# The second input chunk is issued after the first has landed

## What was changed

SyncE issues the load of chunk 0, waits on its semaphore until it has landed, and then issues chunks 1 to 3 and everything behind them in the same order as before.

```diff
-            for k in range(KC):
+            sp.dma_start(xw[:, 0, :, :], xw_t[:, 0, :, :]).then_inc(xw_in[0], 16)
+
+            sp.wait_ge(xw_in[0], 16)
+            for k in range(1, KC):
                 sp.dma_start(xw[:, k, :, :], xw_t[:, k, :, :]).then_inc(xw_in[k], 16)
             sp.dma_start(agbe[:, :], agbe_t).then_inc(agbe_in, 16)
             sp.dma_start(sf[:, :], small_f).then_inc(sf_in, 16)
```

## The program it belongs to

```python
# x: (8, 128, 512) f32; W: (512, 512); A: (8, 16, 512); B: (8, 512, 16)
base = x @ W.T
logits = x @ Wr.T + 5.0 * one_hot(language_ids)      # 8 experts
topw, topi = top_k(logits, 2)
gates = sum(one_hot(topi) * softmax(topw))
h = einsum('btd,erd->bter', x, A)
y = x + base + 2.0 * einsum('bter,bte,eor->bto', h, gates, B)

W1 = weight + einsum('i,ijk->jk', scale * wscale, wq) + dot(scale, wzp)   # wq: (8, 512, 512) int32
b1 = bias + einsum('i,ij->j', scale * bscale, bq) + dot(scale, wzp)
out = y + y @ W1.T + b1
```

## Baseline

| | before |
|---|---|
| median of 3 runs | 69.59 us (69.5 to 70.82) |
| profiled execution, its time | 69.38 us |
| its span | 67.6 us |
| TensorE matmuls busy | 62.5 us (92%), x308 |
| VectorE busy | 45.3 us (67%) |
| ScalarE busy | 27.7 us (41%) |
| chain that ended last, by engine | PE 83%, DMA 6%, DVE 4%, ACT 2% |

### One profiled run, no edit

One profiled execution on the slowest core, in us unless ns is written; L12 is line 12 of the kernel. 1 busy time (PEld: TensorE's weight loads), 2 busy tenths in 40 slices (PEclk: granted clock), 3 DMA queues, 4 the chain that ended last, 5 costly groups with the idle time before them and its releaser, 6 DMA issues.

```text
span 67.6 us, 899 instructions
## 1 busy us (share of the span) xinstructions
PE 62.5 (92%) x308; PEld 50.4 (74%) x308; DVE 45.3 (67%) x101; ACT 27.7 (41%) x51; POOL 12.1 (18%) x27
## 2 busy tenths in 40 slices
PE   2985999999999999999999999999999999999940
PEld 1314868889999888888588878888888788888920
DVE  1009999995599699998599899999999640000000
ACT  5306677977944210000339808500003304954620
POOL 4000004797000294000005900500000000000000
DMA  0899999999999999999930000000000000495462
GB/s 0 177 364 352 397 402 410 439 432 422 431 427 431 412 427 436 407 441 412 446 136 5 0 0 10 0 0 0 0 0 0 0 0 0 185 383 207 155 233 78
DMA packets 3891, 15.30 MB, mean 226 GB/s; under 512 B 688, under 2 KB 944, under 8 KB 2736
## 3 DMA queue, kind: packets, MB, share of 16 engines
q1 hardware_dynamic: 3888, 15.26, 57.1%
HBM read 13.16 MB, written 2.10 MB: 226 GB/s over the span
## 4 chain that ended last, share of the span: by engine, by line
PE 83%; DMA 6%; DVE 4%; ACT 2%; issue 1%; DVEq 0%
PE bank L491 24%; PE bank L493 23%; PE bank L492 23%; PE bank L514 8%; DMA xw<-xw_t 6%; PE bank L516 3%; DVE w_lo L345 2%; PE bank L523 1%; ACT w_hi L291 1%; DVE act_lo L341 1%; ACT xw L326 1%; DVE xw L350 1%; DVE w_hi L438 1%; DVE w_hi L442 0%; DVEq L444 0%
## 5 line engine op out<-in xcount | busy, mean ns | idle before, releaser
L491 PE MATMUL bank<-act_hi,w_hi 128*128 128x512 f32 (+1 forms) x64 | 24.6, 384 | 0.1
L492 PE MATMUL bank<-act_lo,w_hi 128*128 128x512 f32 (+1 forms) x64 | 24.1, 377 | 0.0
L493 PE MATMUL bank<-act_hi,w_lo 128*128 128x512 f32 (+1 forms) x64 | 24.1, 376 | 0.0
L379 DVE SCALAR_TENSOR_TENSOR w<-wq,wcoef,w 128x512 f32<-128x512 int32 x32 | 21.8, 745 | 0.9 <-DMA wq<-wq_t 0.8
L491 PEld LDWEIGHTS bank<-act_hi,w_hi 128*128 128x128 f32 x64 | 12.0, 188 | 2.8 <-DVE w_lo L345 0.5
L493 PEld LDWEIGHTS bank<-act_hi,w_lo 128*128 128x128 f32 x64 | 12.0, 188 | 2.3
L492 PEld LDWEIGHTS bank<-act_lo,w_hi 128*128 128x128 f32 x64 | 12.1, 188 | 2.1
L326 ACT ACTIVATE xw<-bank,b 128x512 f32<-128x512 f32 (+1 forms) x9 | 5.7, 640 | 5.6 <-PE bank L493 5.5
L514 PE MATMUL bank<-ag_hl,act_hi 128*128 128x272 f32 x32 | 7.6, 334 | 0.0
L516 PE MATMUL bank<-ag_hl,act_lo 128*128 128x136 f32 x32 | 7.2, 226 | 0.0
L282 ACT CAST w_hi<-w 128x512 fp32r<-128x512 f32 x4 | 2.5, 622 | 9.9 <-DVE w L379 9.9
(11 more groups left out here) (63 smaller groups left out, 56.7 us busy)
## 6 DMA issues: line engine op xcount, KB each, us to landing
wq<-wq_t SPq DMA_DIRECT2D x8, 1024.0 KB, 15.4
xw<-xw_t SPq DMA_DIRECT2D x4, 512.0 KB, 5.6
out_t<-xw SPq DMA_DIRECT2D x7, 256.0 KB, 2.1
x<-x_t SPq DMA_DIRECT2D x2, 512.0 KB, 7.7
w<-w_t SPq DMA_DIRECT2D x1, 1024.0 KB, 10.0
agbe<-agbe_t SPq DMA_DIRECT2D x1, 528.0 KB, 7.9
out_t<-xw SPq DMA_DIRECT2D x2, 128.0 KB, 1.8
si<-small_i SPq DMA_DIRECT2D x1, 24.0 KB, 6.8
```

The source lines that it names most:

```text
L379: nc.vector.scalar_tensor_tensor(w1[:, q, c], wq[:, j % WQ_SLOTS, i % 2, c], wcoef[:, i:i + 1], w1[:, q, c], ALU.mult, ALU.add).then_inc(d ...
L491: nc.tensor.matmul(dst, w_hi, a_hi, start=first, stop=False)
L492: nc.tensor.matmul(dst, w_hi, a_lo, start=False, stop=False)
L493: return nc.tensor.matmul(dst, w_lo, a_hi, start=False, stop=last)
```

## Expected

The prediction took TensorE to bound the kernel, busy for 92% of the span. Its second chunk starting 1.2 us later gave 69.59 + 1.2 = 70.8 us, with a range of 70.0 to 71.9 us.

## On the chip

Change in run time: +4.2%.

The kernel after took 72.38 us (72.22 to 73.11, 4 runs) against 69.64 us before on the same chip: the ratio is 1.0421, with a 95% interval from 1.0331 to 1.0512. It is slower by about 2.9 us.

What follows compares the result with a forecast made beforehand.

Steps and rivals of the forecast that it cites:

- the forecast 1.2 us: At TensorE's start of the second chunk: 10.15 us instead of 8.94, 1.2 us later, passed on to the end almost one to one.
- the forecast 10.15 us: TensorE's start of the second chunk: a landing at about 8.1 us plus 2.05 us of work behind it.
- TensorE bounds the kernel, and little of what delays it early is made up later.: TensorE, busy for 92% of the span, has hardly a gap from 8.94 us on; delays there reach the end almost fully.
- The first chunk lands 0.3 us earlier, and it doesn't help.: First chunk's load: lands at 4.75 instead of 5.05 us, but its matmuls only end in a longer wait.
- The second chunk takes 3.3 us from issue to landing.: Second chunk's load, issued at the first's landing: 3.3 us, between bounds of 2.75 and 4.31 us, landing at about 8.1 us.
- From landing to TensorE's start 2.05 us.: Behind the second chunk's landing: ScalarE's two copies of 0.62 us, VectorE's 0.69 us and small hand-overs, 2.05 us in all.
- the 72 us that the prediction had named: Slower case for the whole kernel: a queue start of 4.31 us or a lower TensorE clock would give 72 us.
- All later loads slip by 1.8 us, and later waits absorb what exceeds TensorE's delay.: Loads behind the second chunk: about 1.8 us late; VectorE's later waits for ScalarE absorb what exceeds TensorE's 1.2 us.
- A lower clock after the longer wait could cost more.: TensorE after its longer wait: a lower clock was named as one way to reach 72 us.

## Afterwards

### Why the prediction was wrong

The prediction said 70.8 us (70.0 to 71.9), slower by 1.2 us; measured were 72.38 us, about 2.9 us slower by the ratio. Its direction was right. Its size was not. The main cause of the measured 2.9 us is that the whole stream of loads behind the wait came about 3 us late, and that this reached TensorE through a join that the prediction left out, a point where late data holds up work that doesn't use it. The load of the second layer's weight lands 3.10 us late (18.69 instead of 15.59 us at ScalarE), and in ScalarE's program order the shift of that weight stands ahead of the copy that empties the PSUM bank which TensorE's fifth expert tile needs. That tile starts 3.08 us late (21.26 instead of 18.18 us), and the span grows by 3.0 us. Of the 1.9 us between the forecast 1.2 us and this 3.08 us, 0.85 us is the second chunk, which TensorE started at 11.00 us and not at the forecast 10.15 us, and 1.02 us is the join. Four kernels show that one follows the other:

| kernel | weight lands later by | fifth tile starts later by | span longer by |
|---|---|---|---|
| the kernel with the change | 3.10 us | 3.08 us | 3.0 us |
| no wait, the weight issued behind the first int32 piece | 2.68 us | 2.66 us | (2.5 us by the ratio) |
| the wait behind two chunks | 2.61 us | 2.59 us | 2.6 us |
| a wait behind each of the first two chunks | 6.52 us | 6.50 us | 8.1 us (one execution; its clock was lower behind the tile) |

In all four, the tile starts 2.57 us after the shifts do. In the second row TensorE started the second chunk on time (8.86 us), so the late weight is enough by itself.

- **TensorE bounds the kernel, and little of what delays it early is made up later.** Right: the 3.08 us of the fifth tile reach the end as 3.0 us.
- **The first chunk lands 0.3 us earlier, and it doesn't help.** Right: it landed at 4.82 instead of 5.05 us, and a longer warm-up (12 instead of 8 matmuls on zeros) shows that TensorE, done with the first chunk by 9 us, still starts the second at 11.03 us.
- **The second chunk takes 3.3 us from issue to landing.** Mis-sized: 4.18 us. The 3.3 us were picked, without a further reason, between 2.75 us, pieced together from a store of 256 KB (2.1 us) and the rate of 397 GB/s, and the 4.31 us of the first chunk. The nearest row was the first chunk's: a 512 KB load on a drained queue took about what the very first took in the same kernel (4.07 us). Issued alone it took 4.00 us, so the loads behind it cost at most 0.2 us. The Trainium skill, in "DMA: Bandwidth & Descriptors", section "Anatomy of one DMA — SWDGE (gpsimd) path", has about 2.0 us plus the bytes at 436 GB/s for a DMA issued by GpSimd; by that an estimate for 512 KB would be 3.2 us. The loads here are issued by SyncE and not by GpSimd, and the traces have 4.0 to 4.3 us for them; the measurement decides.
- **From landing to TensorE's start 2.05 us.** Right: 9.00 to 11.00 us. With the measured landing this path alone gives 2.06 us, and 71.7 us in all, near the 72 us that the prediction had named for a load as slow as the first. With the first two of ScalarE's copies put ahead of the shifts, so that the join was gone, the kernel took 71.86 us.
- **All later loads slip by 1.8 us, and later waits absorb what exceeds TensorE's delay.** This is the step that failed. The slip was 3.1 us (2.7 us already where the second chunk landed), and it was followed only into VectorE's accumulation, which started 3.11 us late. I looked for the engine that reads the late data, and not for what stands behind that read in the same engine's order. The slack that was taken for granted wasn't there: the distance from the start of ScalarE's shifts to the fifth tile was 2.59 us before, and 2.57 us after, where TensorE waited. Nor was VectorE far off: with ScalarE's join removed, VectorE's late int32 piece made TensorE wait 0.4 us more at the next join, and the span was 70.0 us against 67.6 us before the change.
- **A lower clock after the longer wait could cost more.** It didn't make the difference. With the change, the first chunk's matmuls ran at the lower rate and were done at 10.83 us, 0.17 us before the second chunk was ready; with a longer warm-up they ran at the full rate, and the ratio to the kernel before was the same (1.0429 and 1.0421).

### What to carry to other kernels

A wait on the issuing engine delays the whole stream behind it, here by 3.1 us for a first chunk that came 0.24 us sooner: the next load lands a full issue-to-landing time behind the first, here 4.2 us where it had been 1.25 us, and that time is best read from a load of the same size and kind on a drained queue. Then follow every later load to its reader, and from there to whatever stands behind that read in the reader's program order; a load may reach the critical engine through work that doesn't use its data. Where such a join has no slack, as ScalarE's copies behind the weight shift, put the work that others wait for ahead of the one that waits for a DMA.

### What the runs showed of the hardware

- **A 512 KB load took 4.0 to 4.3 us from issue to landing, each time the queue had run empty.** It was 4.07 us at the start of the kernel and 4.18 us after the wait, and with a wait behind each of the first two chunks 4.00 and 4.30 us, although nothing else was on the queue in the first of these two. In that one, nearly all the data moved within some 2.5 of the 4.00 us. A queue that wasn't empty didn't help: with one chunk still on its way the next took 4.2 us. A store of 256 KB took 2.1 us in the same kernels.
- **The first chunk's matmuls ran at either rate.** The first four took 2.05 us in the kernel after and in the one whose wait stands behind two chunks, and 1.16 us in the kernel before and in the one with a wait behind each of the first two chunks, although all started between 5.54 and 5.83 us behind the same eight warm-up matmuls. The granted clock of these stretches reads 1.00 (2.4 GHz), but where four took 2.05 us their weight loads are 0.43 us apart, as in a stretch where the granted clock read 0.50 (loads at 12.08, 12.51 and 12.93 us in the kernel with the two waits), so this is the 1.2 GHz level. The Trainium skill, in "TensorE: Matmul & The Clock Gate", section "What's actually happening", says that the number of slow matmuls at the start varies between runs of the same kernel. The trace agrees in so far as two kernels whose first chunk started at the same 5.76 us had all twelve matmuls at the higher rate (the weight issued behind the first int32 piece) and at least eight at the lower one (the wait behind two chunks). What decides it stays open here.
- **The granted clock fell after some of TensorE's waits of 2.6 to 2.9 us, and only after TensorE had resumed.** The waits are the idle times ahead of its weight loads. One execution of the kernel with a wait behind each of the first two chunks, by windows (window, its length, busy us and count on PE, PEld, DVE, ACT and POOL, granted clock, DMA share, GB/s):

```profile
8.10:10.70 2.60, 0.45 (x2) 0.03 (x1) 1.57 (x3) 1.14 (x2) 0.00 (x0) 1.00 0.29 85
10.70:12.00 1.30, 1.23 (x5) 1.05 (x6) 0.02 (x1) 0.00 (x0) 0.00 (x0) 0.99 0.87 221
12.00:14.00 2.00, 2.00 (x6) 1.53 (x5) 0.57 (x2) 0.93 (x2) 0.00 (x0) 0.50 1.01 410
...
21.80:24.60 2.80, 0.18 (x2) 0.02 (x1) 1.25 (x5) 2.50 (x4) 0.00 (x0) 1.00 1.02 430
24.60:26.40 1.80, 1.69 (x11) 1.73 (x12) 1.76 (x3) 1.21 (x4) 0.00 (x0) 0.79 1.00 423
26.40:30.00 3.60, 3.60 (x21) 3.60 (x21) 2.30 (x4) 0.77 (x2) 0.00 (x0) 0.63 1.00 419
```

TensorE was almost idle from 8.10 to 10.70 us and from 21.80 to 24.60 us, with the granted clock still at 1.00. It was at 0.50, which is 1.2 GHz, from 12 to 14 us, and on average at 0.79 and then 0.63 behind the second wait. From 24.60 to 30.00 us this took 0.21 x 1.80 + 0.37 x 3.60 = 1.7 us, an estimate close to the 1.6 us by which the span grew more than the 6.50 us of the fifth tile. The traced execution of the kernel with the weight issued behind the first int32 piece shows the same after a wait of 2.67 us:

```profile
18.20:20.80 2.60, 0.14 (x2) 0.00 (x0) 1.24 (x4) 2.52 (x4) 0.00 (x0) 1.00 1.00 422
20.80:23.00 2.20, 2.12 (x13) 2.15 (x14) 2.20 (x5) 1.18 (x4) 0.00 (x0) 0.74 0.99 417
23.00:25.00 2.00, 2.00 (x11) 2.00 (x10) 1.12 (x2) 0.39 (x1) 0.00 (x0) 0.50 1.07 451
```

Three of that kernel's six executions, however, had a mean granted clock of 1.00 and took 72.07 to 72.45 us, against 73.64 us of this one; and in the kernel with the longer warm-up the clock stayed at 1.00 in the traced execution after a wait of 2.51 us. One of the four executions of the kernel after had a mean granted clock of 0.976 too (73.11 us against 72.22 to 72.46 us), and where it fell in that one isn't recorded. So a wait of this length can cost more than itself, and need not; whether the wait is what brings the clock down was not tested.
